# Order of the projection matrices and the staging of the first head, in a graph-attention, attention and expert kernel

### What does this kernel compute?

```python
h = layernorm(x1, ln_g, ln_b)               # 1250 x 512
q, k, v = h @ Wq, h @ Wk, h @ Wv            # 512 x 512 each
q, k = l2norm(q) * qn_g, l2norm(k) * kn_g   # per head of 64 columns
s = causal(q @ k.T * 64**0.5)               # per head
o = softmax(s) @ v
```

### Which lines change?

The matrices are multiplied in the order 1 (keys), 2 (queries), 0 (values). TensorE turns the units of tile t-1 between the second and the third matrix of tile t, and no longer after the transposes of tile t+2. ScalarE squares first, then takes the roots of the same tile, then copies the values. VectorE stores tile t-1, then scales tile t, then makes the low part of tile t+2. In the attention stage the first head's `Q`, `K_hi` and the query difference are made in two pieces, of 512 and 768 columns; the scores of the first chunk wait for the first piece, and the difference of the keys is made after the maxima of the first chunk. The counts that the semaphores are waited for follow.

```diff
@@ project_heads, ScalarE
                 def results(t, b):
-                    act.wait_ge(projected, 3 * t + 1)
+                    for m in range(2):
+                        act.wait_ge(projected, 3 * t + m + 1)
+                        nc.scalar.activation(square[b][m][:, :], psP[b][m + 1][:, :], ACT.Square).then_inc(squared, 1)
+
+                def values(t, b):
+                    act.wait_ge(projected, 3 * t + 3)
                     nc.scalar.activation(V[:, bass.ds(t, 1), :].rearrange("p o d -> p (o d)"), psP[b][0][:, :], ACT.Copy).then_inc(v_read, 1)
-                    for m in range(2):
-                        act.wait_ge(projected, 3 * t + m + 2)
-                        nc.scalar.activation(square[b][m][:, :], psP[b][m + 1][:, :], ACT.Square).then_inc(squared, 1)
...
                         if not last:
                             root(t + 2, b)
-                        if not (first and b == 0):
-                            lengths(t - 1, 1 - b)
                         results(t, b)
+                        lengths(t, b)
+                        values(t, b)
                         if not last:
                             transposed_parts(t + 2, b)
@@ project_heads, VectorE
                             norm(t + 2, b)
                         if not (first and b == 0):
-                            scale(t - 1, 1 - b)
+                            store(t - 1, 1 - b)
+                        scale(t, b)
                         if not last:
                             low_part(t + 2, b)
-                        if not (first and b == 0):
-                            store(t - 1, 1 - b)
@@ project_heads, TensorE
-                    if not first:
-                        pe.wait_ge(v_read, t - 1)
-                    for m in range(3):
+                    for k, m in enumerate(MATRICES):
                         if first and b == 0:
-                            pe.wait_ge(w_lo_ready, m + 1)
-                        if first and b == 0 and m == 2:
+                            pe.wait_ge(w_lo_ready, k + 1)
+                        if k == 2 and first and b == 0:
                             transpose(1, 1)
-                        if not first and m == 2:
+                        elif k == 2:
+                            transpose_heads(t - 1, 1 - b)
+                        if m == 2 and not first:
                             pe.wait_ge(stored, 2 * t - 2)
+                        if m == 0 and not first:
+                            pe.wait_ge(v_read, t - 1)
...
                         if not last:
                             transpose(t + 2, b)
-                        if not (first and b == 0):
-                            transpose_heads(t - 1, 1 - b)
@@ attend, ScalarE
                 rows, others = halves(0)
-                nc.scalar.activation(Q[0][rows, :], QT[rows, 0, :], ACT.Copy).then_inc(first_staged, 1)
-                nc.scalar.activation(K_hi[0][rows, :], KT[rows, 0, :], ACT.Copy).then_inc(first_staged, 1)
-                nc.scalar.activation(K_hi[0][others, :], KT[rows, 0, :], ACT.Copy).then_inc(first_staged, 1)
+                for q0, q1 in FIRST_COLUMNS:
+                    nc.scalar.activation(Q[0][rows, q0:q1], QT[rows, 0, q0:q1], ACT.Copy).then_inc(first_staged, 1)
+                    nc.scalar.activation(K_hi[0][rows, q0:q1], KT[rows, 0, q0:q1], ACT.Copy).then_inc(first_staged, 1)
+                    nc.scalar.activation(K_hi[0][others, q0:q1], KT[rows, 0, q0:q1], ACT.Copy).then_inc(first_staged, 1)
                 nc.scalar.activation(QM[0][rows, :], QT[rows, 0, :], ACT.Copy).then_inc(first_staged, 1)
@@ attend, VectorE
-                stage(0)
-                rows, _ = halves(0)
-                dve.wait_ge(first_staged, 2)
+                rows, others = halves(0)
+                for k, (q0, q1) in enumerate(FIRST_COLUMNS):
+                    dve.wait_ge(first_staged, 3 * k + 1)
+                    nc.vector.tensor_tensor(Q[0][others, q0:q1], QT[rows, 0, q0:q1], Q[0][rows, q0:q1].bitcast(F32),
+                                            ALU.subtract).then_inc(q_split, 1)
+                dve.wait_ge(rows_made, 1)
+                maxima(*SLOTS[0])
+                dve.wait_ge(first_staged, 5)
                 nc.vector.tensor_tensor(K_lo[0][rows, :], KT[rows, 0, :], K_hi[0][rows, :].bitcast(F32),
                                         ALU.subtract).then_inc(k_split, 1)
-                dve.wait_ge(rows_made, 1)
-                maxima(*SLOTS[0])
                 max_row(*SLOTS[0])
```

More of the change, by code:

```diff
@@ L990, in project_heads @@
         x1_ready, x_kept = sem("x1_ready"), sem("x_kept")
+        MATRICES = (1, 2, 0)
         psT = bank[0]
@@ L1063, in pair @@
                             root(t + 2, b)
-                        if not (first and b == 0):
-                            lengths(t - 1, 1 - b)
                         results(t, b)
+                        lengths(t, b)
+                        values(t, b)
                         if not last:
                             transposed_parts(t + 2, b)
-                high_weights(0)
-                high_weights(1)
+                high_weights(MATRICES[0])
+                high_weights(MATRICES[1])
                 root(0, 0)
                 transposed_parts(0, 0)
-                high_weights(2)
+                high_weights(MATRICES[2])
                 root(1, 1)
@@ L1080, in _ @@
                 pair(NT // 2 - 1, False, True)
-                lengths(NT - 1, 1)
             @block.vector
@@ L1153, in pair @@
                         if not (first and b == 0):
-                            scale(t - 1, 1 - b)
+                            store(t - 1, 1 - b)
+                        scale(t, b)
                         if not last:
                             low_part(t + 2, b)
-                        if not (first and b == 0):
-                            store(t - 1, 1 - b)
                 def low_weights(m):
-                    dve.wait_ge(w_hi_ready, m + 1)
+                    dve.wait_ge(w_hi_ready, MATRICES.index(m) + 1)
                     nc.vector.tensor_tensor(W_lo[m][:, :, :], stage[m], W_hi[m][:, :, :].bitcast(F32), ALU.subtract).then_inc(w_lo_ready, 1)
@@ L1167, in _ @@
                 norm(0, 0)
-                low_weights(0)
+                low_weights(MATRICES[0])
                 low_part(0, 0)
-                low_weights(1)
-                low_weights(2)
+                low_weights(MATRICES[1])
+                low_weights(MATRICES[2])
                 prepare(1, 1)
@@ L1183, in _ @@
                 pair(NT // 2 - 1, False, True)
-                scale(NT - 1, 1)
                 store(NT - 1, 1)
@@ L1309, in spread @@
             return range(at(k), at(k + 1))
+        FIRST_COLUMNS = [(0, CQ * P), (CQ * P, NP)]
         RESULT_STEP = [1, 1, 2]
@@ L1432, in stage @@
                     rows, others = halves(h)
[L1433 to L1436, removed]
+                    dve.wait_ge(hi_staged, 3 * h - 2)
                     nc.vector.tensor_tensor(Q[b][others, :], QT[rows, j, :], Q[b][rows, :].bitcast(F32),
@@ L1498, in score @@
                     c, i, k0, k1 = PIECES[s]
[L1499 to L1504, removed]
+                    if h == 0 and s == pieces(c)[0] and c < len(FIRST_COLUMNS):
+                        pe.wait_ge(first_staged, 3 * c + 3)
+                        pe.wait_ge(q_split, c + 1)
+                    elif h > 0 and s == 0:
+                        pe.wait_ge(hi_staged, 3 * h)
+                        pe.wait_ge(q_split, h + 2)
                     if NPC * h + s >= REGIONS:
@@ L1558, in _ @@
                             pe.wait_ge(rows_made, 3)
-                            pe.wait_ge(first_staged, 4)
+                            pe.wait_ge(first_staged, 7)
                         else:
```

### Where does the old version spend its time?

One profiled execution on the slowest core, in us unless ns is written; L12 is line 12 of the kernel. 1 busy time (PEld: TensorE's weight loads), 2 busy tenths in 40 slices (PEclk: granted clock), 3 DMA queues, 4 the chain that ended last, 5 costly groups with the idle time before them and its releaser, 6 DMA issues. The chain is left out here.

```text
span 940.7 us, 12133 instructions
## 1 busy us (share of the span) xinstructions
PE 803.5 (85%) x4129; PEld 642.8 (68%) x4129; DVE 494.4 (53%) x935; ACT 267.2 (28%) x527; POOL 357.0 (38%) x367
## 2 busy tenths in 40 slices
PE   5860797897885689994999999995998999999998
PEld 3540686676764468783677777773886888888886
DVE  5780888778875556757555555522435332222333
ACT  3420000000002433333345454552334123332221
POOL 1005777777770121104345555510204044432332
PEclk9975789798988799996899999997899899999999
DMA  7416798988883100001000000003003011011002
GB/s 183 184 57 163 240 317 282 297 262 291 278 239 114 68 1 0 0 1 45 0 1 2 1 1 1 1 1 96 1 1 93 0 46 46 4 41 45 0 1 109
DMA packets 51043, 82.59 MB, mean 88 GB/s; under 512 B 21300, under 2 KB 25396, under 8 KB 50994
## 3 DMA queue, kind: packets, MB, share of 16 engines
q0 software_dynamic: 12512, 41.61, 14.4%
q1 hardware_dynamic: 33088, 36.33, 11.8%
q10 hardware_dynamic: 5394, 4.03, 1.5%
HBM read 70.07 MB, written 11.88 MB: 87 GB/s over the span
## 5 line engine op out<-in xcount | busy, mean ns | idle before, releaser
L1923 DVE SCALAR_TENSOR_TENSOR X<-psum,gates,X 128x512 f32<-128x512 f32 x80 | 60.0, 751 | 146.9 <-PE psum L1955 146.9
L942 PE MATMUL psum<-G,onehot 128*128 128x260 f32 x468 | 119.9, 422 | 9.3 <-DVE G L868 9.3
L155 POOL DMA_INDIRECT G<-source_table,sources x109 | 109.9, 1008 | 41.2 <-issue 39.6
L942 PEld LDWEIGHTS psum<-G,onehot 128*128 128x128 f32 x468 | 98.4, 212 | 28.2 <-DVE G L868 10.7
L1842 POOL TENSOR_TENSOR hid_lo<-hid,hid_hi 128x1024 fp32r<-128x1024 f32 (+1 forms) x24 | 48.4, 2030 | 136.1 <-ACT hid_hi L1875 136.1
L1529 PE MATMUL psum<-Qs,K_hi 128*128 128x256 f32 (+3 forms) x176 | 89.7, 513 | 3.0 <-ACT PT L1422 2.8
L1460 DVE TENSOR_REDUCE part_max<-psum 128x1 f32<-128x512 f32 (+1 forms) x112 | 60.8, 580 | 45.6 <-PE psum L1510 40.6
L1545 PE MATMUL psum<-w_stage,Vs 128*128 128x512 f32 (+1 forms) x192 | 74.7, 485 | 0.1
L1872 ACT ACTIVATE hid<-psum,b_col 128x512 f32<-128x512 f32 (+1 forms) x48 | 29.5, 615 | 149.2 <-PE psum L1942 135.9
L868 DVE TENSOR_TENSOR G<-G 128x512 f32<-128x512 f32 x109 | 68.1, 691 | 0.9 <-ACT G L910 0.9
L1422 ACT ACTIVATE w_stage<-psum 128x512 f32<-128x512 f32 (+1 forms) x96 | 43.7, 471 | 58.1 <-PE psum L1530 57.7
(11 more groups left out here) (267 smaller groups left out, 1722.9 us busy)
## 6 DMA issues: line engine op xcount, KB each, us to landing
w_stage<-in_L_ffn_W_dram SPq DMA_DIRECT2D x16, 512.0 KB, 4.6
targets_row<-target_table SPq DMA_DIRECT2D x12, 416.0 KB, 10.5
held<-sums SPq DMA_DIRECT2D x13, 260.0 KB
sums<-flush SPq DMA_DIRECT2D x13, 260.0 KB, 3.9
source_table<-row SPq DMA_DIRECT2D x10, 260.0 KB, 2.1
sums<-zeros ACTq DMA_DIRECT2D x1, 2600.0 KB, 9.7
out_dram<-X SPq DMA_DIRECT2D x4, 512.0 KB
G<-source_table,sources POOLq DMA_INDIRECT x109, 4.3
```

The source lines that it names most:

```text
L155: nc.gpsimd.indirect_dma_start(G[0:ne, t, :], None, source_table, bass.IndirectOffsetOnAxis(ap=sources[0:ne, n:n + 1], axis=0)).then_inc(g ...
L942: last = nc.tensor.matmul(psN[b][i], onehot[o][0:ne, t, :], G[b][0:ne, t, i * HALF:(i + 1) * HALF], start=(t == 0), stop=(t == nt - 1))
L1923: nc.vector.scalar_tensor_tensor(X[:, t, :], psE[t % NO][:, :], gates[:, t, bass.ds(e, 1)], X[:, t, :], ALU.mult, ALU.add).then_inc(mixed, 1)
```

### How fast was the old version?

| what | us |
|---|---|
| time, median of 3 runs (942.28 to 945.47) | 944.56 |
| profiled execution, its own time | 942.49 |
| span of the profiled execution | 940.7 |
| TensorE busy with matmuls in the span | 803.5 |
| VectorE / ScalarE / GpSimd busy | 494.4 / 267.2 / 357.0 |
| start of the first product of tiles 2, 3, 4 on TensorE | 338.76, 353.71, 364.03 |
| the same of tiles 5, 6, 7, 8, 9 | 374.68, 384.65, 394.86, 404.81, 413.90 |
| TensorE's wait for the normed tile 2 | 6.19 |
| first instructions of the attention stage | 430.4 |
| mean granted clock of TensorE over the span (share of full speed) | 0.916 |

### Faster or slower?

The kernel now needs 1.2% less time.

Over six runs of each kernel the median went from 942.76 us to 932.16 us (928.91 to 934.50); the ratio to the kernel before is 0.9878, with a 95% interval of 0.9853 to 0.9902, which is 11.5 us of 942.76 (the two medians lie 10.6 us apart). The profiled execution took 929.74 us, its span 928.0 us. The busy times have hardly moved: TensorE 798.4 us (before 803.5), VectorE 494.9 (494.4), ScalarE 267.4 (267.2).

The account below looks back on a forecast made before the run. TensorE was taken to set the pace in the projection. Gains of 5.6 + 1.5 + 2.5 + 0.2 = 9.8 us, less a little for new waits, gave 935.2 us, range 932 to 939 us.

Parts of the forecast that it names:

- the tail: End of the projection, after the products of tile 9: about 5.5 instead of 8 us, a gain of 2.5 us.
- new waits: Whole kernel: a little taken off the summed gain of 9.8 us for waits the change might add, 0.4 us.
- a tile is scaled in the shadow of its own values: Projection: a tile's scaling runs while TensorE multiplies its values, removing the disturbance, small waits and tail: 5.6, 1.5, 2.5 us.
- The disturbance around tile 3: Projection, starts of tiles 2 to 4: TensorE's 1.77 and 2.48 us waits and slow matmuls go, giving back 5.6 us.
- The small waits in tiles 4 to 9: Projection, forecast for tiles 5 to 9: small waits for units go, together 1.5 us.
- the even period that I took as the floor: Projection loop: undisturbed tiles follow each other every 9.8 to 9.85 us.
- The attention's start: Start of attention: first scores can come 1.8 us sooner, but VectorE's work before the maxima is unchanged; gain 0.2 us.
- The 6.2 us before the second pair of tiles: Projection, before the second pair of tiles: these 6.2 us stay, with no gain.
- The other side that I named: Projection: VectorE delays low parts over 1 us per tile, six ScalarE pieces add fixed costs: 946 us; slower given 0.02.

### Why was the forecast too small, and what it had wrong?

The main cause of the gain is that TensorE no longer waits for VectorE inside the projection stage. From tile 2 to the end of the stage its waits for VectorE fell from 10.4 to 1.9 us, and the slow matmuls behind two of them went with them. With the projection part alone the kernel took 930.46 us against 941.95 us before on the same chip, a ratio of 0.9885; with the attention part alone it took 942.29 us, a ratio of 1.0006.

I forecast 935.2 us, 9.4 us less than the 944.56 then known, with 932 us as the lower end. Measured were 11.5 us (ratio 0.9878 of 942.76 us), which puts the kernel at 931.3 us, just below that end. The base was part of the miss: six runs put the kernel before at 942.76 us, from where 932 us allows for 10.8 us, while from 944.56 us it allowed for 12.6. The rest are two terms of the sum that were too small, the loop by 0.9 us and the tail by 1.0 us, and 0.4 us taken off for new waits that did not come.

One step of the mechanism was wrong too. The forecast put all its gains in the projection down to one thing, that a tile is scaled in the shadow of its own values. With the values multiplied first again, and so no such shadow, the kernel still took 932.63 us, against 930.46 us with them last: the loop from tile 4 to tile 9 kept its 47.49 us, and 4.5 of the 5.55 us ahead of tile 4 stayed. What those two gains need is the new order in which VectorE stores and scales, together with the turning of the units one matrix earlier, as is shown below. That the forecast of these terms came out so near with that cause is in part luck.

Term by term, from the trace:

- *The disturbance around tile 3, forecast 5.6 us.* It gave 5.55: the stretch from the first product of tile 2 to that of tile 4 went from 25.27 to 19.72 us. VectorE inverts the last sums there, GpSimd scales rows with them, VectorE normalizes tile 4, and only then, before the change, did it scale tile 1. With the inversion alone moved ahead in the kernel before, the stretch fell to 20.65 us and the kernel took 935.76 us (ratio 0.9937). The change does not remove that chain: it takes the scaling of tile 1 out from behind it. That ends the wait of 2.48 us for the units and the slow matmuls behind it. The wait for the normed tile fell from 1.77 to 0.41 us, and 0.79 us of that is the turning of tile 1, which TensorE now does ahead of it. The forecast's reason, that the normed tile comes earlier because no two stores stand ahead of its inputs, holds for only some 0.45 us: the inversion starts 3.14 us after the first product of tile 2 instead of 3.59 (340.78 less 337.64, against 342.35 less 338.76). The two stores gone are 1.3 us, but the low part of tile 3 ahead of the inversion starts 0.9 us later.
- *The small waits in tiles 4 to 9, forecast 1.5 us.* They gave 2.38. The step that failed is the even period that I took as the floor, 9.8 to 9.85 us; after the change the tiles follow each other in 9.55 to 9.59 us. The trace before had the floor in its rows: 8.30 us for the products of a tile (404.81 to 413.11 for tile 8), 0.43 us to turn the next tile (362.80 to 363.23) and 0.79 us to turn units (413.11 to 413.90), together 9.52. The period of 9.95 us which I had read as nearly undisturbed still held a wait:

```profile
403.14 0.60 PE L1194 MATMUL psum<-ident,qkv_Hn 128*128 128x128 f32 x4
...
403.97 1.09 PE L1221 MATMUL psum<-ident,s_then_sums_then_results 128*128 128x128 f32 x8 [0.23 <-DVE s_then_sums_then_results L1134]
```

- *The tail, forecast 2.5 us.* It gave 3.47: from the first product of tile 9 to the end of the stage 13.06 us instead of 16.53. Here the shadow of the values does count, but the term was too small: I had put 5.5 us between the last product and the end of the stage, where 8.10 us had passed (422.33 to 430.43), and it became 3.84 us (414.07 to 417.91). VectorE began the sums of tile 9 at 412.26, well inside the products of the values. Of the 4.26 us gained there the 0.79 us go that TensorE now spends on turning tile 8 ahead of the last matrix. With the values multiplied first and all else of the change kept, the stretch took 15.61 us. By the times of the kernels the order of the matrices is worth some 2 us of the gain, with intervals that overlap; by the traces it is 3.6 us, 2.55 in the tail and 1.06 ahead of tile 4.
- *The attention's start, forecast 0.2 us.* It gave nothing (the row of maxima begins 7.38 us into the stage instead of 7.35), for the reason given: VectorE has the same work ahead of that row. TensorE's first scores came 1.9 us earlier and were not waited for.
- *"A little off for new waits", 0.4 us.* There were none: the three terms that moved sum to 5.55 + 2.38 + 3.47 = 11.4 us, near the 11.5 us measured. The traces with the projection part alone and with the attention part alone repeat the three, 5.56, 2.39 and 3.47 us. A further 1.06 us of the trace, between tile 1 and tile 2 (10.48 us instead of 11.54), does not come from the change, as far as the runs show. After the long wait for tile 2 TensorE's granted clock rose from its 1.2 GHz level to that of 2.4 GHz sooner: it is 0.74 up to 331 us after the change and 0.50 before it, and the second group of four matmuls took 1.16 us instead of 1.91. With the same code of this stage and the attention of before, that group took 1.91 us and the stretch 11.38; in the kernel before with only the inversion moved the stretch took 10.91. The Trainium skill says, in "TensorE: Matmul & The Clock Gate", Part 1, that the number of slow matmuls at the start varies from run to run for the same kernel. These traces agree: with the same code of the stage, two groups of four were slow at the start of this stretch with the projection part alone, and one after the whole change.
- *The 6.2 us before the second pair of tiles, forecast to stay.* They stayed: tile 2 came in its normed form at 326.39 us instead of 326.45.
- *The other side that I named*, VectorE starving the products or the fixed costs of six copies, did not come: from tile 2 to the end of the stage TensorE waits 0.4 us for VectorE's normed tile and 1.5 us for the last units, and nothing else. The copies on ScalarE took 0.61 to 0.63 us for 512 columns and 0.83 to 0.84 for 768, where 1280 had taken 1.25 to 1.27; they are off the path. The Trainium skill gives 186 ns and 0.833 ns per element for such an instruction ("ScalarE: Activation LUTs", What ACT_TABLE_LOAD costs), by which 768 elements would be 0.826 us as an estimate; the trace agrees.

What I had not seen is how the parts hang together. With the turning of the units put back behind all products of the tile and the rest of the change kept, the kernel took 942.99 us, no faster than before: VectorE stores before it scales and normalizes, and waits in that queue for the late turning, so that TensorE waits 7.5 us for normed tiles in place of units. With the turning moved forward alone, and the scaling left a tile behind, it took 985.18 us: the units were not ready, TensorE waited 5.0 us a tile, and its clock fell each time. The early turning and the new order of VectorE's and ScalarE's work are of use only together, for tiles 2 to 9. In the tail the early turning alone was worth 1.2 us (15.36 us instead of 16.53), all the rest of the change without it nothing (16.53 us), and the whole 3.47. Whether the gain of the loop comes from the scaling in its own turn or from the stores ahead of the scaling was not tried apart.

### What carries over to other kernels?

In a loop over tiles in which two engines hand work to each other both ways, look at the order of the queue on each side: an operation that waits for the other engine holds back everything behind it, and moving one half of the exchange can cost more (43 us here) than both halves together bring (11.5 us). Measure the floor of the period from the busy rows of the pacing engine (8.30 + 0.43 + 0.79 us here, against 9.55 to 9.59 us measured after the change), not from the fastest period seen, which may still hold a wait. Before giving an engine a head start, add up what the next engine in the chain has to do ahead of the first result that is needed: where that stays the same, as here, the head start (1.9 us) brings nothing.

### What did the runs show of the hardware?

A wait of 5 us on TensorE cost more than its length here. In the run with the turning moved forward alone, each of these waits was followed by about 2.5 us of extra time at the lower clock: eight transposes in 1.96 us instead of 1.04, and the two groups of products behind them in 2.06 and 1.74 us instead of 1.17 and 1.07. The granted clock was 1.00 in the 5.7 us of products ahead of such a wait (394.3 to 400 us) and 0.52 in the 5.1 us behind it (405 to 410.1). Over the stretch from 340 to 380 us it was 0.79 there; in the stage after the change (326 to 417.9 us) it was 0.98, and before it (326 to 430.4 us) 0.94. Behind waits of 1.5 us and less no product of the projection stage was slowed: with the values multiplied first, TensorE waited 1.47 us for the normed tile 4, and the four products behind it took 1.18 us.
